# Attention and routing stage of a mixture-of-experts kernel: the order of each pair's routing, where the second norm runs, and when the weights are scaled and split

## What was changed

- All 16 groups are routed in their own step (`HALF = NG`), in an order between the two of before: the gate's products early in the step, marks, places and weights of group 1 on after the scores of the next tile. Group 0 keeps the early order.
- The second norm of a group is applied by ScalarE (`second_norm`); VectorE makes only its factor and offset.
- The factor 1/4 of the scores moves into the copy of the queries, so the negated row maximum is one VectorE instruction.
- Maxima of the weights: steps 4 to 19. Shared factor: step 22. Splitting: one piece in each of steps 23 to 30, two in 31 to 34, eight after the loop. TensorE copies each high half into PSUM (`keep`, two banks shared with the scores), and `lo` reads it from there, in two instructions.
- GpSimd applies the first norm of tiles 2 to 4 and spreads the values of tiles 0 to 3, ahead of its scatters.
- Second phase: ScalarE issues three of the first row loads in place of six; SyncE issues the others.

```diff
-            wT_ps = turn[0:3, 0, :]
-            wmax_ps = turn[:, 1, 0:3]
+            hi_ps = s_ps[:, 2:4, :]
+            wT_ps = r_ps[0:3, 6 * E + P:6 * E + 2 * P]
+            wmax_ps = r_ps[:, 6 * E + 2 * P:6 * E + 2 * P + 3]
...
-            EARLY = 3
-            MAX_PER_STEP = {k: 2 if k % 2 else (1 if k in (14, 18, 22, 26) else 0) for k in range(9, 28)}
-            MAX_OF = {k: range(sum(MAX_PER_STEP[i] for i in range(9, k)), sum(MAX_PER_STEP[i] for i in range(9, k + 1)))
-                      for k in MAX_PER_STEP}
-            MAX_LAST, SHARE_AT = 27, NT - 2
-            SPLIT_OF = {NT - 1 + i: range(2 * i, 2 * i + 2) for i in range(4)}
-            SPLIT_LAST = range(8, 3 * NWP)
+            FIRST_MAX = 4
+            EARLY, HALF = 1, NG
+            ON_POOL = (2, 3, 4)
+            VALUES_ON_POOL = 4
+            MAX_PER_STEP = {k: 1 if k % 2 else 2 for k in range(FIRST_MAX, 20)}
+            MAX_OF = {k: range(sum(MAX_PER_STEP[i] for i in range(FIRST_MAX, k)),
+                               sum(MAX_PER_STEP[i] for i in range(FIRST_MAX, k + 1))) for k in MAX_PER_STEP}
+            MAX_LAST, SHARE_AT = 19, 22
+            ALONE = NT - 2 - SHARE_AT
+            SPLIT_OF = {SHARE_AT + 1 + i: range(i, i + 1) for i in range(ALONE)}
+            SPLIT_OF.update({NT - 1 + i: range(ALONE + 2 * i, ALONE + 2 * i + 2) for i in range(4)})
+            SPLIT_LAST = range(ALONE + 8, 3 * NWP)
...
-                        sp.wait_ge(lo_done, n - RINGW - 3 * NWP + 1)
-                if n >= 3 * NWP:
+                        sp.wait_ge(lo_done, 2 * (n - RINGW - 3 * NWP + 1))
+                if n - 3 * NWP in SPLIT_LAST:
                     j = NT - 8 + (n - 3 * NWP) // 4
                     sp.wait_ge(scat[j % XR], 16 * TOP_K * (j // XR + 1))
...
+            def half_of(i, ap, c):
+                return ap[:, c] if i // NWP < 2 else ap[:, c * WPIECE * D // 2:(c + 1) * WPIECE * D // 2]
+
+            def split_keep(i, c):
+                if i // NWP < 2:
+                    return hi_ps[:, c, 0:WPIECE * INTER].rearrange("p (e i) -> p e i", e=WPIECE)
+                return hi_ps[0:INTER, c, 0:WPIECE * D // 2]
...
+                        wait(pe, lo_done, 2 * split_before(j - 1))
...
+                    def keep(i):
+                        pe.wait_ge(hi_made, i + 1)
+                        rows, dst = stage_shape(i), split_dst(i, 0)
+                        for c in range(2):
+                            wait(pe, lo_done, 2 * i - 1 + c)
+                            nc.tensor.matmul(split_keep(i, c), identh[0:rows, 0:rows], half_of(i, dst, c),
+                                             start=True, stop=True).then_inc(hi_done, 1)
...
-                        early = g is not None and g < EARLY
-                        behind = late if late is not None and late >= EARLY else None
-                        if early:
+                        soon = g is not None and g < HALF
+                        behind = late if late is not None and late >= HALF else None
+                        if soon:
                             turn_x(g)
                         if has(k - 1):
                             turn_exp(k - 1, 1)
-                        if early:
+                        if soon:
                             gate(g)
                         if has(k - 1):
                             values(k - 1)
-                        if early:
+                        if g == 0:
                             turn_marks(g)
                         if has(k + 1):
                             scores(k + 1)
-                        if early:
+                        if g == 0:
                             places(g)
+                        elif soon:
+                            turn_marks(g)
                         if behind is not None:
                             turn_marks(behind)
                         if k == SHARE_AT:
                             pe.wait_ge(wmax_done, 1)
...
+                            pe.wait_ge(weigh_step, WEIGH * turned_before(k + 1))
...
-                        if g is not None and not early:
+                        if g is not None and not soon:
...
+                        if soon and g > 0:
+                            places(g)
...
+                        for i in split_pieces(k):
+                            pe.wait_ge(sc_done, min(k + 2, NT))
+                            keep(i)
...
+                    for i in SPLIT_LAST[0:2]:
+                        keep(i)
...
+                    for i in SPLIT_LAST[2:]:
+                        keep(i)
...
-                        nc.scalar.activation(qT[:, :, :], turn[:, 0:KT, :], ACT.Copy).then_inc(q_done, 1)
...
-                                                        bias=nmax[b][:, h:h + 1], scale=Q)
+                                                        bias=nmax[b][:, h:h + 1])
...
+                    def second_norm(g):
+                        act.wait_ge(rstd2_made, g + 1)
+                        wait(act, xt2_done, g)
+                        wait(act, xl_done, 2 * g)
+                        for t in range(2):
+                            nc.scalar.activation(xn2[t][:, :], xs[:, 2 * g + t, :], ACT.Identity, bias=nmr2[:, t:t + 1],
+                                                 scale=rstd2[:, t:t + 1]).then_inc(xn2_done, 1)
...
+                            last = nc.scalar.activation(half_of(i, dst, c), half_of(i, src, c), ACT.Copy,
+                                                        scale=inv2[0:rows, i // NWP:i // NWP + 1])
+                        last.then_inc(hi_made, 1)
 
                     act.wait_ge(warm_set, 1)
...
+                        behind = late if late is not None and late >= HALF else None
+                        if soon:
+                            second_norm(g)
                         if has(k - 1):
                             turned_exp(k - 1, 0)
-                        if early:
+                        if soon:
                             features(g)
                         if has(k - 1):
                             turned_exp(k - 1, 1)
                         if k == 2:
                             queries(3)
...
-                        if early:
-                            high(2 * g)
-                            high(2 * g + 1)
+                        if g is not None and not soon:
+                            second_norm(g)
+                        if g == 0:
+                            high(0)
+                            high(1)
...
                             gate_exps(g)
                             marks(g)
...
-                        if k == 0:
-                            norm(2)
-                        if g is not None and not early:
+                        if g is not None and not soon:
...
                             marks(behind)
-                        if has(k):
+                        if k >= VALUES_ON_POOL and has(k):
...
                             gate_exps(behind)
-                        if g is not None and not early:
...
-                        if has(k + 3) and k != 1:
+                        if has(k + 3) and k + 3 not in ON_POOL:
...
-                        nc.vector.tensor_scalar(nmax[b][:, :], smax[:, :], -Q, None, ALU.mult).then_inc(nmax_done, 1)
+                        nc.vector.tensor_reduce(nmax[b][:, :], sc[b][:, :, :], AX.X, ALU.max, negate=True).then_inc(nmax_done, 1)
 
...
-                            wait(dve, xl_done, j - 1)
-                            nc.vector.tensor_scalar(xn2[t][:, :], xs[:, j, :], mv2[:, t, 0:1], rstd2[:, t:t + 1],
-                                                    ALU.subtract, ALU.mult).then_inc(xn2_done, 1)
+                        nc.vector.scalar_tensor_tensor(nmr2[:, :], mv2[:, :, 0], -1.0, rstd2[:, :], ALU.mult, ALU.mult
+                                                       ).then_inc(rstd2_made, 1)
 
                     def low(j):
                         dve.wait_ge(xh_done, j + 1)
...
+                                                           inv2[0:rows, i // NWP:i // NWP + 1], split_keep(i, c),
+                                                           ALU.mult, ALU.subtract).then_inc(lo_done, 1)
 
                     nc.vector.memset(warm[:, :], 0.0).then_inc(warm_set, 1)
-                    nc.vector.memset(sc[0][:, :, :], MASKED / Q).then_inc(sc_set, 1)
...
-                        if early:
+                        if soon:
                             pick(g)
                         if has(k - 1):
                             attend(k - 1)
-                        if stats_of is not None and stats_of < EARLY:
+                        if stats_of is not None and stats_of < HALF:
                             second_stats(stats_of)
-                        if early:
-                            low(2 * g)
-                            low(2 * g + 1)
-                            weigh(g)
+                        if g == 0:
+                            low(0)
+                            low(1)
```

(126 more changed lines are left out.)

## What the kernel has to compute

```python
# x, ctx (64, 64, 256); HEADS = 16, HIDDEN = 256, INTER = 96, N_EXPERTS = 32, TOP_K = 8
x = x + tanh(g_xattn) * attention(layernorm(x), ctx, ctx)        # causal, 16 heads of 16
h = layernorm(x).reshape(4096, 256)
probs = softmax(h @ gate_w)
w, sel = top_k(probs, 8);  w = w / sum(w)
# each token goes to 8 of the 32 experts; an expert has 2 * 4096 * 8 / 32 slots, later tokens drop out
y = (silu(xg @ w_gate) * (xg @ w_up)) @ w_down                   # per expert, xg its rows
x = x + tanh(g_ffn) * (sum of w_slot * y over each token's slots)
```

## Baseline

| What | Value |
|---|---|
| time, median of 3 | 879.57 us (877.68 to 880.53) |
| profiled execution | 880.42 us, span 878.6 us |
| mean granted TensorE clock | 0.81 of full |
| busy over the span: PE, DVE, ACT, POOL | 78%, 81%, 65%, 62% |
| the 256 scatters of the first phase (L1030) | first starts at 48.4 us, last at 395.9 us |

### Its profile

How to read it: one execution, slowest core, us unless ns; L and a number is a source line. 1 busy time by engine, 2 the same in 40 slices (tenths; PEclk the granted TensorE clock), 3 DMA queues, 4 the chain that set the end, 5 groups by cost and what they waited for, 6 DMA issues and landing times.

```text
span 878.6 us, 27031 instructions
## 1 busy us (share of the span) xinstructions
PE 687.4 (78%) x7391; PEld 550.2 (63%) x7391; DVE 708.2 (81%) x2214; ACT 569.9 (65%) x1475; POOL 544.2 (62%) x586
## 2 busy tenths in 40 slices
PE   3877777877877725205999999999999999968776
PEld 2655565665656624004787787788888777757554
DVE  7777899999999947772888888888888888867876
ACT  5877987887878826363777777777777777750000
POOL 3067747777777777780777777677777677770000
PEclk9998555555555555556999999999999999998999
DMA  8645656877663365694777777777777777798997
GB/s 236 185 158 186 192 178 224 263 253 236 196 219 140 122 211 182 217 279 128 211 224 221 222 222 216 220 222 228 225 226 226 225 221 224 224 357 341 422 422 321
DMA packets 138606, 202.63 MB, mean 231 GB/s; under 512 B 50656, under 2 KB 114144, under 8 KB 135136
## 3 DMA queue, kind: packets, MB, share of 16 engines
q1 hardware_dynamic: 106880, 118.15, 45.6%
q0 software_dynamic: 26112, 77.63, 23.4%
q10 hardware_dynamic: 5472, 5.13, 1.8%
HBM read 114.07 MB, written 86.77 MB: 229 GB/s over the span
## 4 chain that ended last, share of the span: by engine, by line
PE 43%; DMA 6%; DVE 4%; issue 2%; ACTq 1%; ACT 0%; DVEq 0%; SPq 0%
PE gu_ps L1115 20%; PE y_ps L1136 10%; PE xT_ps L1104 7%; DMA yl<-ytab 5%; PE hT_ps L1126 4%; PE y_ps L1162 1%; DVE yv L1275 1%; DVE xs L1282 1%; DVE ysum L1280 1%; DMA ytab<-yb,ids 1%; DVE ysum L1277 1%; ACTq L1194 0%; ACTq L1195 0%; DVE yb L1255 0%; ACT hb L1184 0%
## 5 line engine op out<-in xcount | busy, mean ns | idle before, releaser
L1293 POOL DMA_INDIRECT ytab<-yb,ids x288 | 277.8, 965 | 115.2 <-issue 80.3
L1030 POOL DMA_INDIRECT xg<-xrow,slots x256 | 257.7, 1007 | 129.0 <-issue 72.8
L1115 PE MATMUL gu_ps<-wgu,xT 128*128 x1728 | 193.0, 249 | 8.9 <-issue 1.8
L1115 PEld LDWEIGHTS gu_ps<-wgu,xT 128*128 128x128 f16 x1728 | 129.2, 97 | 69.0 <-issue 46.6
L561 ACT ACTIVATE pr<-sc,nmax 128x64 f32<-128x64 f32 x512 | 125.3, 339 | 0.9 <-DVE nmax L700 0.9
L1136 PE MATMUL y_ps<-wdn,hT 96*128 x864 | 118.2, 272 | 0.1
L1104 PE MATMUL xT_ps<-identh,xt 128*128 128x128 f16 x1152 | 89.2, 221 | 34.7 <-DMA xt<-xg 34.7
L1184 ACT ACTIVATE hb<-hf,wfac 128x192 f16<-128x192 f32 x144 | 65.5, 455 | 67.2 <-DVE hf L1240 67.2
L1240 DVE SCALAR_TENSOR_TENSOR hf<-gu_ps,xt,sg 128x96 f32<-128x96 f32 x288 | 83.5, 314 | 20.2 <-issue 19.4
L1255 DVE COPY yb<-y_ps 128x512 f32<-128x512 f32 x144 | 98.4, 683 | 0.8 <-PE y_ps L1136 0.8
L1104 PEld LDWEIGHTS xT_ps<-identh,xt 128*128 128x128 f16 x1152 | 75.3, 99 | 35.6 <-DMA xt<-xg 35.5
(11 more groups left out here) (186 smaller groups left out, 1075.7 us busy)
## 6 DMA issues: line engine op xcount, KB each, us to landing
xt<-xg SPq DMA_DIRECT2D x282, 152.0 KB
yl<-ytab SPq DMA_DIRECT2D x26, 1024.0 KB, 13.6
cdup<-in_ctx_dram SPq DMA_DIRECT2D x64, 128.0 KB
stage<-in_L_ffn_w_gate_dram SPq DMA_DIRECT2D x16, 384.0 KB, 5.3
stage<-in_L_ffn_w_up_dram SPq DMA_DIRECT2D x16, 384.0 KB, 4.4
stage<-in_L_ffn_w_down_dram SPq DMA_DIRECT2D x16, 384.0 KB, 5.0
xg<-zrow SPq DMA_DIRECT2D x32, 152.0 KB
ytab<-yb,ids POOLq DMA_INDIRECT x288
```

Of the source, the lines that this page charges most:

```text
L1030: nc.gpsimd.indirect_dma_start(xg, bass.IndirectOffsetOnAxis(ap=slots[b][:, j % 2, c:c + 1], axis=0), xrow[:, j % XR, :], None).then_inc(s ...
L1115: last = nc.tensor.matmul(gu_ps[b][:, t * GU:(t + 1) * GU], xT[b][:, t, src + half, :], wgu[:, part, half, bass.ds(at, GU)], start=(i == 0 ...
L1293: nc.gpsimd.indirect_dma_start(ytab_all, bass.IndirectOffsetOnAxis(ap=ids[q % RI][:, t:t + 1], axis=0), yb[r][:, t, :], None).then_inc(yb_ ...
```

## Expected

GpSimd's scatters, 20.2 us per group of 16, were taken to end phase one. From 879.6 us, minus 9.6 (hole), 4 (last scatters) and 3 (loads), plus 2 (later routing) and 2 (splitting), gave about 867 us, range 853 to 884.

## On the chip

New time over old: 0.9959, so close to no change.

| What | Before | After |
|---|---|---|
| time, median of 15 | 880.53 us | 876.89 us |
| ratio after / before | | 0.9959 (95% interval 0.9947 to 0.9970) |
| profiled execution, its span | 880.42, 878.6 us | 878.03, 875.5 us |
| last of the 256 scatters ends | 396.9 us | 387.1 us |
| last low half of the weights ends | 394.8 us | 395.4 us |

The change saves 0.41%, 3.6 us, where 12.6 us were forecast. The scatters end 9.7 us earlier, but the second phase starts only 3.1 us earlier. (The profiled execution of 880.42 us is none of the three times given for the kernel before.)

What follows compares the result with a forecast made beforehand.

Steps and rivals of the forecast that it cites:

- the last scatters: End of phase one: moving half of the late splitting into the loop gives back 4 of roughly 8 us of slow scatters.
- the end of phase one: End of the first phase: GpSimd's scatters were taken to end it, a group of 16 needing 20.2 us.
- "2 us" for splitting in the loop: Loop from step 23: two low halves a step on VectorE, as much on ScalarE, replacing the maxima, cost 2 us.
- the hole before group 3: GpSimd's wait for routing where the order changes: one order for all groups removes 9.63 us.
- The feared loss of 2 us from routing groups 1 and 2 later: Early loop: groups 1 and 2 are routed after the next tile's maxima, 2 us later.
- The loads: Start of phase two: three loads fewer on ScalarE, about 1 us each, give 3 us.
- The rival: Loop: one order leaves 21.5 us a group, 13 groups lose 17 us, time 884 us; slower was given 0.21.

## Review

### Why the prediction was wrong

**Main cause.** The change made the kernel 3.6 us faster (ratio 0.9959) and not 12.6 us, because the copies of the weights' high halves stood at the end of TensorE's step. Each waited there for ScalarE's last work of the step or VectorE's mask, and the next tile's transposes waited behind it. With those copies moved behind the next step's transposes, and nothing else changed, the kernel took 865.61 us, ratio 0.9825: 1.3% or 11.8 us faster than the change as made. That this is close to the 867 us that were forecast is in part chance, as two other terms were off, one each way (the last scatters and the end of phase one, below).

**The step that failed: "2 us" for splitting in the loop.** The prediction priced the work that moves from after the loop into steps 23 to 30 by what it adds to VectorE and ScalarE, and gave nothing for TensorE's copy, whose own 0.8 us a piece look harmless. What counts is the copy's place in TensorE's fixed order. GpSimd's 16 scatters of a group (two tiles) need 20.2 us, but in these steps the groups' scatters started 23.6 to 23.9 us apart. From the start of group 10 to that of group 13 it was 62.7 us before and 71.4 after, 8.8 us more, so that a lead of 10.6 us over the kernel before shrank to 1.8. With the copies moved it was 64.2 us, 1.6 more than before, near the 2 us that were put on VectorE's and ScalarE's added work. Of the roughly 3.6 us a group over the scatters' pace, 2.5 came from the copy's place; with the copies taken out altogether the groups were still routed about 21 us apart, so most of the remaining 1.1 is not the copies' either. VectorE was busy 33 of 48 us there and ScalarE 39: a wait, not load.

**The second miss: what ends phase one.** The sum took for granted that the scatters still end it. They did before: last scatter 396.9 us, last low half 394.8. After the change the last scatter ended at 387.1 us, but the low halves at 395.4, since they follow the last routing, which the slow steps delayed, and six pieces remained, each a round between TensorE and VectorE of 1.56 us. Of 9.7 us gained on the scatters only 3.1 us reached the start of phase two. The two ends do not weigh the same: phase two started 6.0 to 6.2 us behind the last scatter in each trace where the scatters came last (before, without the copies, and with late routing order), and 4.1 to 4.5 us behind the last low half where that came last. So, as an estimate from these figures, about 4 us was all that the kernel before could gain from faster scatters alone. The start moved to 388.5 us when the copies alone were moved, and the low halves still ended the phase (384.4 us, scatters 377.5). Without any copies the low halves were done at 377.0 us and the scatters again ended the phase, at 386.7.

**Right: the hole before group 3.** The forecast took 9.6 us for the wait where the order of routing changed. From the start of group 2's scatters to that of group 3's the trace has 29.8 us before and 20.3 after. The feared loss of 2 us from routing groups 1 and 2 later did not come: group 1 waited 2.45 us for its routing where it waited 1.02, group 2 not at all, and it started 0.1 us later than before. The slow steps then took nearly all of this gain back.

**Right in sign, wrong in size and cause: the last scatters.** Forecast: 4 us back, since reading the weights slowed them. Measured: 28.1 us for the last 16 before, 20.1 after, so 8.0 us back. It was not the reading. With the splitting as late as before, the DMA share at 1.07, but the low half made with a PSUM operand, the last 16 took 20.3 us. With the splitting in the same steps and both operands in SBUF they took 25.7, and 5.35 us of that were one scatter that ended 0.84 us behind VectorE's unbroken run of ten low-half instructions. The kernel before has the same picture, in GpSimd's timeline and VectorE's:

```profile
371.31 5.46 POOL L1030 DMA_INDIRECT xg<-xrow,slots  x1 [0.30 <-issue]
...
388.70 1.88 POOL L1030 DMA_INDIRECT xg<-xrow,slots  x1 [0.30 <-issue]
```

```profile
370.57 5.36 DVE L840 SCALAR_TENSOR_TENSOR wgu<-stage,inv,wgu 128x384 f16<-128x384 f32 x10
...
388.46 1.28 DVE L843 SCALAR_TENSOR_TENSOR wdn<-stage,inv,wdn 96x1024 f16<-96x1024 f32 x1 [0.90 <-ACT wdn L597]
```

The first pair costs 4.5 us, and the other 3.5 us or so are scatters of 1.1 to 1.9 us beside single low halves or pairs of them; the one at 388.70 us also ends 0.84 us behind VectorE's instruction.

The Trainium skill, SBUF — State Buffer, section "Who interferes with whom", says that a VectorE instruction with two SBUF inputs contends with a GpSimd instruction that reads SBUF, and that one with at most one SBUF input, outside the two-port modes, does not; by that rule these traces agree, 5.46 us against 0.96.

**The loads: right by the times, not settled by the profiles.** Forecast 3 us for three loads fewer on ScalarE. With six loads there again the kernel took 879.95 us, ratio 0.9993 against 0.9959: 3.0 us, with half-intervals of 1.5 and 1.1 us. But 3.1 us from the earlier start of phase two and 3.0 from the loads would make 6.1, and 3.6 were measured; and in the profiled executions phase two took 475.7 us from TensorE's first transposes to the end both before and after, and 476.1 with six loads again. What the loads are worth beside an earlier start is not shown.

**The rival** (the single order alone leaves the loop at 21.5 us a group, and the time at 884 us) did not come: from group 1 to group 10 the scatters' groups started 20.2 to 20.9 us apart. The loop did fall behind, but by the copies. What share the new order and the move of the norm to ScalarE have each was not separated: with the late order put back for groups 3 to 15 the kernel took 890.42 us, as ScalarE waited 17.9 us for the norm's factor between 120 and 250 us where it waited 9.0, and the groups followed 21.3 to 23.4 us apart even before the splitting.

### What to carry to other kernels

When work goes into a loop, ask of each new instruction what it waits for and what stands behind it in its engine's order. Here a copy of 0.8 us a step, which waited for another engine's last work of the step, made a group of two steps 2.5 us longer. When a chain that ends a phase gets shorter, find the second-longest before adding up gains: here it ended only 2 us behind, and left 4 us to gain. And where GpSimd's DMAs are the pace, look for long scatters under unbroken runs of VectorE before blaming the DMA traffic.

### What was not expected of the hardware

A scatter of GpSimd that normally takes 0.96 us took 5.46, 8.86 and 5.35 us in three traces, each time ending 0.84 us after an unbroken run of 10 or 12 VectorE instructions with two tensor inputs in SBUF. Single instructions of 1.28 us stretched a scatter to as much as 1.88 us in the kernel before. Runs of four to eight of the shorter ones (0.55 us each) let scatters through at 1.3 us at most; why only the longer runs hold one to their end is not shown. A run of ten with the second tensor input in PSUM left every scatter at 0.96 us.
